# Moving the gate tiles, the router and one set of statistics by up to one step in a scan kernel

**Profile.** One profiled execution on the slowest core, in us unless ns is written; L12 is line 12 of the kernel. 1 busy time (PEld: TensorE's weight loads), 2 busy tenths in 40 slices (PEclk: granted clock), 3 DMA queues, 4 the chain that ended last, 5 costly groups with the idle time before them and its releaser, 6 DMA issues.

```text
span 1645.4 us, 25273 instructions
## 1 busy us (share of the span) xinstructions
PE 1394.9 (85%) x8781; PEld 998.8 (61%) x8781; DVE 1281.1 (78%) x1714; ACT 901.2 (55%) x2401; POOL 1078.5 (66%) x958
## 2 busy tenths in 40 slices
PE   6689999999999597798789689789879878978667
PEld 4467667776676475466467457557546646745543
DVE  4684665546332698998989899899899899989993
ACT  3333332332322765865766766676686676675641
POOL 0343323222122688898888897898888888889870
PEclk9699999999999898899999999999999999999587
DMA  9421222101000101100300210110020030010001
GB/s 311 171 104 34 103 78 77 52 26 39 1 27 31 65 1 34 58 1 1 104 1 1 67 37 1 52 52 1 23 81 1 1 103 1 1 65 27 0 1 39
DMA packets 32531, 77.17 MB, mean 47 GB/s; under 512 B 3810, under 2 KB 4866, under 8 KB 31892
## 3 DMA queue, kind: packets, MB, share of 16 engines
q1 hardware_dynamic: 32404, 75.55, 13.7%
HBM read 66.99 MB, written 8.55 MB: 46 GB/s over the span
## 4 chain that ended last, share of the span: by engine, by line
PE 24%; DVE 19%; POOL 13%; issue 8%; ACT 6%; DVEq 0%; ACTq 0%; POOLq 0%
DVE h L2041 11%; POOL dbu L1869 6%; DVE acc L2054 6%; POOL h L1891 5%; PE ps_h L1411 5%; PE ps_o L1435 4%; PE ps_m L1374 2%; ACT ps_a L1618 2%; PE ps_m L159 2%; PE ps_m L161 2%; PE ps_m L160 2%; PE ps_h L1399 1%; PE ps_s L1374 1%; ACT ab L1683 1%; POOL rms L1927 1%
## 5 line engine op out<-in xcount | busy, mean ns | idle before, releaser
L2041 DVE TENSOR_TENSOR_SCAN h<-ps_a,carry,dbu 128x512 f32<-128x512 f32 x512 | 628.1, 1270 | 17.6 <-ACT carry L1631 6.2
L1869 POOL TENSOR_TENSOR dbu<-dtu,b_all 128x1024 f32<-128x1024 f32 x256 | 604.0, 2359 | 45.1 <-DVE h L2041 31.6
L1618 ACT ACTIVATE ps_a<-dt,a_neg 128x256 f32<-128x256 f32 (+1 forms) x1024 | 444.2, 468 | 199.6 <-DVE h L2041 198.8
L1411 PE MATMUL ps_h<-ident,h 128*128 128x128 f32 x1536 | 234.6, 296 | 124.0 <-DVE acc L2054 109.6
L1411 PEld LDWEIGHTS ps_h<-ident,h 128*128 128x128 f32 x1536 | 186.8, 152 | 183.0 <-DVE h L2041 138.8
L2054 DVE SCALAR_TENSOR_TENSOR acc<-ps_h,c_cur,acc 128x512 f32<-128x512 f32 x384 | 268.5, 741 | 8.8 <-PE ps_h L1411 8.3
L709 POOL TENSOR_TENSOR hid_l<-hid,hid_h 128x256 f16<-128x256 f32 (+1 forms) x88 | 76.8, 875 | 159.1 <-ACT hid_h L600 159.0
L1891 POOL TENSOR_TENSOR h<-h,c_all 128x1024 f32<-128x1024 f32 x64 | 150.9, 2358 | 13.2 <-ACT carry L1631 13.2
L159 PE MATMUL ps_m<-h_h,wi_h 128*128 128x256 f16 x440 | 122.3, 278 | 15.9 <-DVE u L2076 10.7
L592 ACT ACTIVATE sil<-ps_gu 128x256 f32<-128x256 f32 (+1 forms) x88 | 33.9, 385 | 180.3 <-PE ps_gu L161 180.3
L1435 PE MATMUL ps_o<-wo,y 128*128 128x512 f32 x224 | 111.6, 622 | 12.5 <-DVE y L2128 12.3
(11 more groups left out here) (333 smaller groups left out, 2862.0 us busy)
## 6 DMA issues: line engine op xcount, KB each, us to landing
b_all<-bt_scratch SPq DMA_DIRECT2D x32, 512.0 KB, 4.5
wm<-in_wmod SPq DMA_DIRECT2D x7, 1024.0 KB, 5.0
wo<-in_wmod SPq DMA_DIRECT2D x5, 1024.0 KB, 9.5
xa<-in_x SPq DMA_DIRECT2D x8, 512.0 KB, 4.3
stage<-in_W_in SPq DMA_DIRECT2D x4, 1024.0 KB
x_scratch<-x SPq DMA_DIRECT2D x8, 512.0 KB, 3.1
c_all<-bt_scratch SPq DMA_DIRECT2D x8, 512.0 KB, 6.0
x<-x_scratch SPq DMA_DIRECT2D x8, 512.0 KB, 3.7
```

The lines of the kernel that those rows point to most:

```text
L1411: tr = pe.transpose(ps_h[:, t, j * P:(j + 1) * P], h[:, s % RING, j, t * P:(t + 1) * P], W["ident"][:])
L1618: ex = nc.scalar.activation(ps_a[:, j, j % 2:], dt[:, m, j % 2:], ACT.Exp, scale=a_neg[:, m, st:st + 1])
L1869: nc.gpsimd.tensor_tensor(dbu[:, s % AHEAD], dtu[:], b_all[:, st, :].unsqueeze(1).to_broadcast([P, DG, CH]), ALU.mult).then_inc(S["db_mul" ...
L2041: nc.vector.tensor_tensor_scan(h[:, s % RING, two].rearrange("p j t -> p (j t)"), ps_a[:, two].rearrange("p j t -> p (j t)"), dbu[:, s % A ...
```

**Old kernel.**

| what | value |
|---|---|
| time, median of 3 | 1640.59 us (1640.29 to 1647.62) |
| profiled execution: its time, its span | 1647.62 us, 1645.4 us |
| TensorE matmul busy | 1394.9 us (85%) |
| VectorE busy | 1281.1 us (78%) |
| GpSimd busy | 1078.5 us (66%) |
| ScalarE busy | 901.2 us (55%) |
| mean granted TensorE clock | 0.944 |
| in 900 to 1044 us: VectorE, GpSimd, TensorE, ScalarE busy | 134.03, 126.32, 122.06, 98.11 of 144 us |

**Reference program.**

```python
proj = hidden_states @ W_in.T
x, gate = (proj[..., :D_IN], proj[..., D_IN:])          # D_IN = 1024
...
x = jax.nn.silu(xc)                                      # xc: causal convolution of x, 4 taps
ssm = x @ W_x.T                                          # 32 + 16 + 16 columns
ts, Bm, Cm = (ssm[..., :R], ssm[..., R:R + N], ssm[..., R + N:])
ts = rms_forward(ts); Bm = rms_forward(Bm); Cm = rms_forward(Cm)
dt = jax.nn.softplus(ts @ W_dt.T + b_dt)
def step(state, inp):
    dt_t, B_t, C_t, u_t = inp
    dA = jnp.exp(dt_t[..., None] * A)
    state = state * dA + (dt_t * u_t)[..., None] * B_t[:, None, :]
    y = jnp.einsum('bdn,bn->bd', state, C_t)
    return (state, y)
...
y = ys.transpose(1, 0, 2) + x * D
y = y * jax.nn.silu(gate)
return y @ W_out.T
...
base = jnp.einsum('bsd,od->bso', x, base_W)
logits = jnp.einsum('bsd,ed->bse', x, router_W)          # 8 experts, the top 2 are used
```

**Modification.** Step 0: TensorE does `turn_y(p, 4)` ahead of the gate tiles 4 and 5, and not behind them; VectorE takes the statistics of the next input ahead of the addition of the last state of the chunk before, and not behind it. Steps 17 and 18: the router of `p` and the gate tile 0 of `n` move from step 17 to step 18, and behind `wx` and the turn of its result `turn_ss`; ScalarE takes in the router and the tanh of gate tile 0 one step later, VectorE the product `sg` of gate tile 0 as well. The steps of the top-2 choice, of its exponential, of the gap and of the weights stay where they were, as their offsets from `RA_AT` shrink by one.

```diff
--- before.py
+++ after.py
@@ -65,9 +65,9 @@
 XT_AT = {6 + m: (m,) for m in range(KI)}
 T4_AT = {12: (0,), 14: (1,)}
 YA_AT = {16: (0,), 17: (2,)}
-RA_AT = 17
+RA_AT = 18
 WX_AT = 17
-GA_AT = {17: (0,), 19: (1,), 20: (2,), 21: (3,)}
+GA_AT = {18: (0,), 19: (1,), 20: (2,), 21: (3,)}
 TSB_AT = 22
 DT_AT = {23: (0, 1), 24: (2, 3), 25: (4, 5), 26: (6, 7)}
 MID_AT = 26
@@ -1506,15 +1506,11 @@
                     turn_h(i, s - 1)
                 elif st > JOIN_AT + 2:
                     turn_h(i, s)
-                if s == 0:
-                    for m in GB_AT[0]:
-                        gate_tile(i, m)
                 if p is not None:
                     for m in YB_AT.get(s, ()):
                         turn_y(p, m)
-                if s:
-                    for m in GB_AT.get(s, ()):
-                        gate_tile(i, m)
+                for m in GB_AT.get(s, ()):
+                    gate_tile(i, m)
                 if n is not None:
                     for t in T3_AT.get(s, ()):
                         turn_in_a(n, t)
@@ -1523,12 +1519,6 @@
                 if p is not None:
                     for q in WO_AT.get(s, ()):
                         out_projection(p, q)
-                if p is not None and s == RA_AT:
-                    pe.wait_ge(S["t4_lo"], p * TT + TT)
-                    router(p)
-                if n is not None:
-                    for m in GA_AT.get(s, ()):
-                        gate_tile(n, m)
                 for m in YA_AT.get(s, ()):
                     turn_y(i, m)
                 if n is not None and s == WX_AT:
@@ -1540,6 +1530,12 @@
                         turn_in_b(p, t)
                 if n is not None and s == TSB_AT:
                     turn_tsb(n)
+                if n is not None:
+                    for m in GA_AT.get(s, ()):
+                        gate_tile(n, m)
+                if p is not None and s == RA_AT:
+                    pe.wait_ge(S["t4_lo"], p * TT + TT)
+                    router(p)
                 if n is not None:
                     for m in DT_AT.get(s, ()):
                         dt_tile(n, m)
@@ -1775,10 +1771,7 @@
                     x_in(n, m, False)
                 for m in at_slot(XT_AT, s, 3):
                     x_tanh(n, m, False)
-            if p is not None and s == RA_AT + 1:
-                router_in(p)
             if n is not None and s == WX_AT + 1:
-                gate_tanh(n, 0)
                 ss_in(n)
             if n is not None and s == WX_AT + 2:
                 squares(n)
@@ -1787,10 +1780,11 @@
                     high(p, t, S["t4_mm"], S["t4_hi"], h4_h, ps_o[:])
             if n is not None and s == TSB_AT + 1:
                 tsb_in(n)
+            if p is not None and s == RA_AT + 1:
+                router_in(p)
             if n is not None:
                 for m in at_slot(GA_AT, s):
-                    if m:
-                        gate_tanh(n, m)
+                    gate_tanh(n, m)
                 for m in at_slot(DT_AT, s):
                     dt_abs(n, m)
                 if s == 23:
@@ -1806,7 +1800,7 @@
                     dt_log(n, 1)
                 if s == 30:
                     nc.scalar.preload_act_table_set("exp_and_others")
-            if p is not None and s == RA_AT + 5:
+            if p is not None and s == RA_AT + 4:
                 router_exp(p)
             if p is not None and s == MID_AT + 1:
                 mid_in(p)
@@ -1978,9 +1972,9 @@
                 dt_add(i, 1, first)
             if p is not None and s == 12:
                 inv_std_b(p)
-            if p is not None and s == RA_AT + 6:
+            if p is not None and s == RA_AT + 5:
                 gap_of(p)
-            if p is not None and s == RA_AT + 9:
+            if p is not None and s == RA_AT + 8:
                 weigh(p)
             if s == 12:
                 fold_carry(i, 1, first)
@@ -2152,6 +2146,9 @@
             for s in range(STEPS):
                 scans(i, s, first)
                 st = s % NS
+                if n is not None and s == 0:
+                    dve.wait_ge(S["xa_loaded"], n * 16)
+                    statistics(n - 1, xa, S["stats_a"], S["aggr_a"])
                 if n is not None:
                     for m in at_slot(XT_AT, s, 4):
                         make_u(n, m)
@@ -2161,9 +2158,6 @@
                     add_state(i, s - 2)
                 elif (st == 0 or st > JOIN_AT + 2) and not (first and s == 0):
                     add_state(i if s else i - 1, (s - 1) % STEPS)
-                if n is not None and s == 0:
-                    dve.wait_ge(S["xa_loaded"], n * 16)
-                    statistics(n - 1, xa, S["stats_a"], S["aggr_a"])
                 if p is not None:
                     for m in at_slot(YB_AT, s):
                         make_y(p, m)
@@ -2194,7 +2188,7 @@
                     mean_squares(n)
                 if n is not None and s == WX_AT + 5:
                     rms_apply(n)
-                if p is not None and s == RA_AT + 3:
+                if p is not None and s == RA_AT + 2:
                     choose(p)
                 if p is not None:
                     for q in at_slot(BASE_AT, s):
```

**Predicted.** The prediction took VectorE to set the pace in the second layer, with short waits for TensorE and GpSimd. It added +5 us for step 0 and +2 us for steps 17 and 18 to 1640.6: 1647 us, range 1631 to 1664.

**Effect.** Slower: a run takes 0.96% more time than it did.

The changed kernel takes 1659.45 us (1658.2 to 1660.08) against 1643.16 us before: 16.3 us more, a ratio of 1.0096 with a 95% interval of 1.0067 to 1.0125. It is slower by over 0.5%, by more than twice the 7 us that the prediction named, and inside its range of 1631 to 1664 us.

A forecast was written before the change was run, and what follows sets the result against it.

The forecast's parts named there:

- The clock fall in step 0: Step 0, TensorE: idle 2.95 us ahead of the turn, then turn and gates at half speed for some 3.7 us.
- +0.8 us a chunk: Step 0: net loss on each of six chunks with both neighbours, +5 us; projection ends near 964.6 against 964.0 before.
- The failed step: Step 0: later turn and gates set against the projection at full speed, half of its 3.68 us before.
- Steps 17 and 18: TensorE idles up to 3.5 us, W_x product may run slow; step 22's root wait absorbs most; +0.3 us a chunk, +2 us.
- The sum: Whole kernel: the step 0 and steps 17 and 18 losses together, +7 us on 1640.6.
- The rival: Step 0: clock stays up in the new gap, projection 1.2 us earlier in seven chunks, about 1632 us; faster by over 0.5%: 0.22.

**Why the prediction was right in direction and too small in size.**

**The main cause.** The change opened two idle gaps on TensorE: one of 2.92 us ahead of the output turn in step 0, in the third to seventh chunk, and one of 3.16 us ahead of a turn and the product with W_x in step 17, in the second to seventh. Behind each of them TensorE's clock fell to the low one of its two levels (1.2 and 2.4 GHz) while it did work that VectorE was soon waiting for. With both gaps filled by repeated matmuls the changed kernel fell from 1659.45 to 1649.39 us, although TensorE had more to do and the repeated matmuls delay other work in some chunks; so the low clock behind the gaps is worth some 10 of the 16.3 us, or more. A late chunk, one of the fifth to seventh of eight, grew by 3.6 us (132.9 to 136.5 us): 1.3 us of it is the slow product in step 19, and 2.3 us lie in steps 0 to 5, of which about 1.5 are the clock and 0.7 the order. For the move of the router and gate tile 0 the cause is isolated: alone it cost 12.2 us, and with its gap filled 1.6 us, a ratio of 1.0009 with an interval of 0.9997 to 1.0021.

**The clock fall in step 0: right.** The prediction had TensorE idle 2.95 us ahead of the turn, and the clock fall there, so that turn and gates take 5.6 us. The gap was 2.92 us, the granted clock over most of the gates behind it 0.59, the step of the gate matmuls 0.21 us instead of 0.11 in the slow part, and turn and gates took 5.28 us. The runs show that the gap is the joint work of both reorderings: with TensorE's order alone changed it was 1.38 us and the time 1641.77 us against 1642.92; with VectorE's alone there was no new gap and the time was 1642.61 us against 1642.29.

**Its size: wrong, +0.8 us a chunk for a measured 1.5 on average, and 2.3 in the late chunks.** The failed step set the loss off against a slow output projection in the kernel before (3.68 us at a clock of 0.53), read from the fourth chunk and taken for all. Before, the gap of 2.15 us ahead of the projection was followed by the low clock in the third and fourth chunk only; in the fifth, sixth and seventh the projection took 1.98 us at a clock of 1.00. So there was nothing to win back in these. In steps 0 to 5 the new loss was 0.8 and 0.6 us in the third and fourth chunk, about what was predicted, 0.5 us in the second, where no fall came, and 2.3 us in each of the three late ones.

**The part that is order and not clock: 0.7 us a chunk.** The prediction's own figures hold it: with the clock up its gates end near 961.0 us, where the projection before began at 960.3. But it was set against the same slow projection and so came out as a gain. The turn now waits for additions that end behind the statistics. Turn and gates (0.44 and 3.24 us at full clock, from 5.43 us into the chunk) then end at 9.1 us by this estimate, when y has been ready since 8.2; before, the projection began at 8.4. One chunk bears it out: with the step 0 reordering alone, the one chunk whose clock stayed up behind the 2.92 us gap began its projection at 9.1 us and took 22.9 us for steps 0 to 5, 0.7 more than the 22.2 of the late chunks before and 1.4 to 1.6 under the chunks whose clock fell. With the gaps filled it was 23.1 us, as the fill itself delays the turn by 0.16 us.

**Steps 17 and 18: the gap and the slow product were right, that a wait absorbs them was wrong.** The prediction had TensorE idle up to 3.5 us, the product with W_x at the low clock, and most of the delay hidden in VectorE's wait for GpSimd's root in step 22, so that 0.3 us a chunk was left. The gap was 3.16 us and the product 4.98 us instead of 3.67. But the wait was already spent: router and gate tile 0 now stand behind the turn of that product, which lengthened steps 20 and 21 by 3.6 us, and steps 22 and 23 gave back 3.6. The root was then ready when VectorE came, and the 1.3 us of the product went through whole. The prediction counted one slack against one delay and left the second delay, the queue behind the turn, out of the sum. With the gap filled, the queue delay stayed (VectorE still waited 1.85 us for the tanh) and cost nothing measurable: the slack did absorb one of the two. The first chunk, which has no router, shows the other side: there the two delays are smaller, 1.6 us each, steps 22 and 23 gave back 3.3 us, and both were absorbed.

**The sum.** +7 us on 1640.6 was named; 16.3 on 1643.16 was measured. The two traces differ by less, 13.1 us (spans of 1645.4 and 1658.5 us), as the traced execution of the kernel before was the longest of its four. By these traces the second to seventh chunk grew by 14.8 us together: 8.8 us in steps 0 to 5 (6 times 1.5) and 7.7 in steps 19 to 23 (6 times 1.3), less 1.6 in steps 6 to 18, where a slow stretch of one chunk before did not recur. The last chunk added 2.1 us up to the start of its last scans, which the prediction had not counted. From there on the changed kernel was 2.2 us shorter (37.7 against 39.9 us), the cause of which is open, and its first scan of the second layer came 1.5 us earlier. The reordering of step 0 alone cost 10.3 us and the move of the router and gate tile 0 alone 12.2; whether they overlap is open. No term of the prediction's working adds up to the upper part of its range: that 1659.45 us lies inside it is owed to the width of the range and not to the sum.

**The rival** on the other side was a clock that stays up in the new gap of step 0, with a projection that ends 1.2 us earlier in each of seven chunks and a time near 1632 us. In the changed kernel the clock fell behind this gap in every chunk from the third to the seventh. And where it stayed up, in the one chunk above and with the gaps filled (1649.39 us), steps 0 to 5 were 0.7 to 0.9 us longer than in the late chunks before, not shorter: the gain was also reckoned against the slow projection of the fourth chunk.

**The two levels.** The Trainium skill (TensorE: Matmul & The Clock Gate, What's actually happening) states that the array has two clock levels, full and half, and that idleness brings the lower one; the traces agree, with starts 0.11 us apart ahead of the fall and 0.21 us behind it. The section "Loop structure matters more than you think" of the same page of the Trainium skill advises issuing matmuls back to back; here the 10 us won by repeated matmuls in two gaps say the same.

**What to carry to other kernels.**

Independent work that stands ahead of a wait on TensorE did two jobs in this kernel: it got done, and it kept the clock up for what came behind the wait. A gap of 2.92 us cost about 1.5 us and one of 3.16 us cost 1.3, by what ran behind them and not by their own length. Before moving such work, find the gap it leaves, and price the matmuls behind it that others wait for at the low clock. Look at both engines that are reordered, as here neither order alone opened the gap of 2.92 us. Read a clock fall in several iterations before counting it as won or lost, and when a wait is to absorb a delay, first add up every delay that ends in it.

**What was not expected of the hardware.**

The same gap of 2.15 us on TensorE, ahead of the output projection in the same place of the loop, was followed by a clock of 0.50 to 0.53 in the third and fourth chunk and by 1.00 in the three behind them. The traces of other kernels that keep this gap differ again: with the router and gate tile 0 moved alone the projection behind it was slow in none of these five chunks, with the gap of step 17 filled as well in one, and with only VectorE's order in step 0 changed (a gap of 2.04 us) in three.

Where the fall begins also differs. With the router and gate tile 0 moved alone, the product with W_x behind the gap of 3.16 us made step 19 take 4.4 us in some chunks and 5.6 or 5.7 us in others of one execution. With the step 0 reordering alone the 2.92 us gap was followed by a fall in four of the five chunks from the third to the seventh: in two of them the turn already ran at half pace, in two the first gate matmuls were still 0.11 us apart. The gap of 1.38 us brought none in any chunk. Why the clock falls in one chunk and not in the next, with the same work around it, is open.
